# Splitting one DMA-issuing queue into three in an eight-core attention and Hadamard-FFN block

## What was changed

The three kinds of transfers that SyncE issued in the middle stage now come from three engines. GpSimd issues the pieces' loads, at the head of a phase, ahead of its casts of that phase; the wait for the sums and casts that empty the buffer goes with the issue. ScalarE issues the store of a fold, after the eviction and in most places after one more activation. SyncE keeps the loads of W2's slices and of the first pass's result, with nothing else between them. Sizes, buffers, semaphores and arithmetic stay.

```diff
@@ sync
-            def load_piece(q): ...
-            def store_fold(u): ...
-            for q in range(3):
-                load_piece(q)
-            nq = 3
-            for n in range(-1, NPH - 3):
-                while nq < 2 * HT and piece_made(nq - 3)[2] < n:
-                    load_piece(nq)
-                    nq += 1
+            for n in range(NPH - 3):
                 if n == 0:
                     eng.wait_ge(s1_full, s1_tiles)
                     for u in range(4):
                         load_w2(u)
                 if n == F2_AT:
-                    store_fold(NF1 - 1)
                     for v in range(8):
                         load_t1(v)
                 for u in fold_items(n):
-                    if u not in (0, NF1):
-                        store_fold(u - 1)
                     if u < NF1:
                         if u + 4 < NF1:
                             load_w2(u + 4)
                     elif u - NF1 + 8 < NF2:
                         load_t1(u - NF1 + 8)
-                    if u == NF1 + NF2 - 1:
-                        store_fold(u)
@@ gpsimd
+            def load_piece(q):
+                if q == 0:
+                    eng.wait_ge(s1_full, full(("wvo", 1, DT - 1)))
+                if q >= 3:
+                    sums, casts, _ = piece_made(q - 3)
+                    eng.wait_ge(wsum, sums)
+                    eng.wait_ge(wcast, casts)
+                eng.dma_start(out=cols(wst, q % 3, 2048), in_=w13[q]).then_inc(wst_in[q % 3], 16)
+            for q in range(3):
+                load_piece(q)
+            nq = 3
             for it in w_items(-1, POOL_PARTS):
                 cast_piece(it)
             for n in range(NPH):
+                while nq < 2 * HT and piece_made(nq - 3)[2] < n:
+                    load_piece(nq)
+                    nq += 1
                 if n == F1_AT - 1:
                     cast_w2(0)
@@ scalar
+            def store_fold(u):
+                eng.wait_ge(fold_free, u + 1)
+                c, a = u % NF1 // HT, u % HT
+                dst = t1_wr[a, :, :, c * 512:(c + 1) * 512] if u < NF1 else w2x_wr[TT + a, :, c, :]
+                eng.dma_start(out=dst, in_=cols(foldev, u % 4, 512)).then_inc(fold_out[u % 4], 16)
...
+                def store_behind(m):
+                    if m in behind:
+                        store_fold(behind[m])
                 gate = n % 2 == 0
                 copy_product(n, "M3")
                 evict_behind("M3")
                 if gate and n >= 2:
                     store_hid(n - 1)
+                store_behind("M3")
                 evict_behind("M5")
                 if gate:
                     silu(n, "c12")
+                store_behind("M5")
                 copy_product(n, "M4")
                 evict_behind("M4")
                 if gate:
                     silu(n, "c21")
+                store_behind("M4")
                 copy_product(n, "M1")
                 evict_behind("M1")
+                store_behind("M1")
                 evict_behind("M7")
                 if gate:
                     silu(n, "c11")
+                store_behind("M7")
+                if gate:
                     silu(n, "c22")
```

More of the change, by code:

```diff
@@ L356, in _ @@
                 load_wv(1, dt)
[L359 to L366, removed]
             def load_w2(u):
@@ L383, in load_t1 @@
                               in_=s_t1[a * 128:(a + 1) * 128, c * 512:(c + 1) * 512]).then_inc(t1_in[v % 8], 16)
[L385 to L389, removed]
             def load_res(tb, g):
@@ L438, in _ @@
                         load_t1(u - NF1 + 8)
-                    if u == NF1 + NF2 - 1:
-                        store_fold(u)
-            assert nq == 2 * HT
             eng.wait_ge(wsum, len(wsum_no))
```

## What the kernel has to compute

```python
xn = _layernorm(x)                                  # x: 8 x 2048 x 2048, one batch element per core
# attention, 16 heads of 128, rank 64; the scores are the same for all heads
scores = jnp.einsum('hr,bir,bjr->bhij', ones, xn @ Wq.T, xn @ Wk.T)
attn = softmax(scores)
a = (attn @ heads(xn @ Wv.T)) @ Wo.T
# feed-forward, H = 8192, fwht = normalised Walsh-Hadamard transform over H
hidden = fwht(silu(xn @ W1.T) * (xn @ W3.T))
f = hidden @ W2.T
out = x + a + f
```

## The kernel as it stood

| | |
|---|---|
| time, median of 3 runs | 3443.74 us (3435.52 to 3713.84) |
| profiled execution, its own time | 3427.33 us |
| its span on the slowest core | 3425.6 us (cores 3411.8 to 3425.6) |
| granted TensorE clock, by core | 0.992 to 0.995 |
| TensorE matmul busy | 3274.0 us, 96% of the span |
| VectorE / ScalarE / GpSimd busy | 1496.6 / 793.2 / 652.0 us |
| one cast of a W2 slice on GpSimd (L531) | 749 ns, 256 of them |
| one eviction of a fold on ScalarE (L794) | 594 ns, 512 of them |
| from issue to landing: a piece; a fold's store in the first and in the second pass; a W2 slice | 6.7; 6.1 and 4.8; 5.9 us |

### Profiler output for the unedited kernel

The page is one execution under the profiler, slowest core; times in us unless marked ns, Lnnn a source line. Parts: engine busy times, 40 slices in busy tenths (PEclk is TensorE's granted clock), DMA queues, the critical chain, the costliest instruction groups (busy, mean ns, idle before and its releaser), DMA issues.

```text
span 3425.6 us, 47295 instructions; the slowest of 8 cores (3411.8 to 3425.6 us)
## 1 busy us (share of the span) xinstructions
PE 3274.0 (96%) x14928; PEld 1474.9 (43%) x15232; DVE 1496.6 (44%) x2048; ACT 793.2 (23%) x1271; POOL 652.0 (19%) x721
## 2 busy tenths in 40 slices
PE   7999999999999999989999999999999999999999
PEld 3544344444444444434444444444444444444444
DVE  3405725777777766756767676770000000000000
ACT  1522213333333333333434434320000000000000
POOL 3121312444444434311212121210000000000000
PEclk9999999999999999999999999999999999999999
DMA  9653424676767676646565655449778669558553
GB/s 305 218 166 129 163 77 142 190 224 195 224 197 216 200 208 196 197 154 202 184 189 184 190 184 188 155 114 314 218 238 241 191 205 279 181 177 283 181 172 111
DMA packets 288994, 666.49 MB, mean 195 GB/s; under 512 B 61808, under 2 KB 168304, under 8 KB 242160
## 3 DMA queue, kind: packets, MB, share of 16 engines
q1 hardware_dynamic: 241408, 578.91, 54.5%
q10 hardware_dynamic: 44896, 75.61, 6.6%
q0 software_dynamic: 2448, 8.91, 0.7%
HBM read 521.24 MB, written 134.22 MB: 191 GB/s over the span
## 4 chain that ended last, share of the span: by engine, by line
PE 83%; DMA 9%; issue 3%; DVE 3%; POOL 2%; SPq 1%; ACT 0%; DVEq 0%; POOLq 0%; ACTq 0%
PE ps L1013 35%; PE ps L1038 31%; PE ps L922 6%; PE ps L903 5%; DMA s_w2x<-foldev 4%; PE ps L988 3%; DMA w2f<-w 3%; DVE wc L616 1%; DMA arena<-s_w2x 1%; DMA wof<-wo 1%; POOL w2b L531 1%; DVE rt L642 1%; POOL wc L524 1%; PE ps L964 0%; PE ps L951 0%
## 5 line engine op out<-in xcount | busy, mean ns | idle before, releaser
L1038 PE MATMUL ps<-arena 128*128 128x512 bf16 x5017 | 1100.0, 379 | 7.5 <-DMA arena<-s_w2x 2.1
L1013 PE MATMUL ps<-xnT,wc 128*128 128x512 bf16 x4005 | 947.2, 380 | 4.8
L1038 PEld LDWEIGHTS ps<-arena 128*128 128x128 bf16 x5120 | 499.9, 98 | 607.4 <-issue 2.5
L1013 PE MATMUL ps<-xs,wc 128*128 128x512 bf16 x3029 | 729.2, 384 | 11.9 <-POOL w2b L531 6.9
L642 DVE TENSOR_TENSOR rt<-rt,ps 128x512 f32<-128x512 f32 x768 | 515.1, 685 | 501.9 <-PE ps L1013 474.5
L1013 PEld LDWEIGHTS ps<-xnT,wc 128*128 128x128 bf16 x4096 | 397.8, 98 | 480.0 <-issue 5.9
L717 DVE TENSOR_TENSOR outb<-ps,xr 128x1024 f32<-128x1024 f32 x30 | 35.3, 1219 | 1002.7 <-PE ps L1038 1002.7
L1013 PEld LDWEIGHTS ps<-xs,wc 128*128 128x128 bf16 x3072 | 302.1, 99 | 364.1 <-issue 18.3
L616 DVE TENSOR_TENSOR wc<-wst 128x512 bf16<-128x512 f32 x512 | 396.5, 795 | 0.0
L794 ACT ACTIVATE foldev<-ps 128x512 bf16<-128x512 f32 x512 | 304.1, 594 | 311.0 <-PE ps L988 182.5
L522 POOL CAST wc<-wst 128x512 bf16<-128x512 f32 x256 | 196.2, 787 | 823.5 <-PE ps L1013 801.8
(11 more groups left out here) (42 smaller groups left out, 702.3 us busy)
## 6 DMA issues: line engine op xcount, KB each, us to landing
arena<-s_w2x SPq DMA_DIRECT2D x160, 1024.0 KB, 5.7
wst<-w SPq DMA_DIRECT2D x128, 1024.0 KB, 6.7
w2f<-w SPq DMA_DIRECT2D x256, 256.0 KB, 5.9
s_hid<-hout ACTq DMA_DIRECT2D x128, 256.0 KB, 2.8
s_t<-foldev SPq DMA_DIRECT2D x256, 128.0 KB, 6.1
t1b<-s_t SPq DMA_DIRECT2D x256, 128.0 KB, 4.6
s_w2x<-foldev SPq DMA_DIRECT2D x256, 128.0 KB, 4.8
arena<-s_hid SPq DMA_DIRECT2D x32, 1024.0 KB, 11.2
```

Source lines behind the costliest of these rows:

```text
L1013: mm = eng.matmul(bank(PROD.index(m)), wc_part(mat, m, k // 4)[:, (k % 4) * 128:(k % 4 + 1) * 128], cols(xop, k, 512), start=(k == 0), sto ...
L1038: return eng.matmul(bank(blk % 2 * 4 + tt), res_slot(tb, g)[:, k * 512 + tt * 128:k * 512 + (tt + 1) * 128], cols(w2x_slot(n), k, 512), st ...
```

## Measured

Change in run time: -1.2%.

The changed kernel takes 0.9881 times the time of the kernel before (95% interval 0.9852 to 0.991), which is 31 to 51 us less of 3441 us; the ratio itself stands for 41 us. Its two executions with every core at a granted clock of 0.993 or more took 3395.74 and 3397.26 us (the ratio leaves out the other two, in which one die ran at a lower clock and which lift the median to 3482.09 us), and the kernel before took 3418.28 to 3428.49 us in the eight of 25 later executions that had every core at 0.991 or more.

The account below looks back on a forecast made before the run. TensorE was taken to bound the kernel, busy 3274.0 of 3425.6 us, with 90 us of waits as ceiling. -46.5 + 27 gave about -20 us: 3422 us predicted, 8 times in 10 between 3385 and 3465 us.

Parts of the forecast that it names:

- 46.5 us won at the second pass and ahead of it: Middle stage: TensorE's waits for late evictions and for the second pass's first slice go, up to 46.5 us won.
- 27 us lost in the first: First pass: GpSimd's issue ahead of its cast makes folds 1.7 us late in one of four of 64 phases, 27 us.
- all 35.6 us of waits for evictions: At the folds: TensorE's 35.6 us waiting for ScalarE's evictions goes once stores no longer stand behind a piece's load.
- the 10.9 us for the second pass's first slice: Start of second pass: TensorE's single 10.9 us wait goes, since the first loads no longer stand behind the last store.
- a cast of W2 comes 1.7 us late: Folds behind M4, first pass: sum's end at 1033.71, issue 0.53 us and cast 0.75 us make the fold 1.7 us late.
- GpSimd's late casts: At the folds: TensorE's 43.8 us waiting for GpSimd's casts of W2 stays, as their order behind sums needing M2 is untouched.

## Review

### Why the prediction came out right, and which of its steps did not

The forecast was 3422 us, about 20 us less than before: 46.5 us won at the second pass and ahead of it, 27 us lost in the first (from 3443.74 us that sum gives 3424). Measured were 41 us less by the ratio (31 to 51 us) and 28.4 us less by the medians of the cores' spans. Direction and limits held. The mechanism held in part: the order on SyncE was what held up the stores, but what held up the second pass's first loads were two pieces' loads, and not the store ahead of them, as forecast; the forecast left out a gain of 25 us in the first pass, and did not see that GpSimd, while it waits, no longer slows VectorE. That the total came near the measured one is in part luck.

The main cause, outright, is one moved wait. A piece's load, with its wait for VectorE's last sum of a phase, stood in SyncE's program order ahead of the fold's loads and stores; now it stands in GpSimd's. The gap (from the last fold of the first pass, phases 2 to 65, to the first fold of the second, from phase 67 on) and the second pass took 745.7 us together before and 710.1 us after, 708.2 us with the pieces' loads alone moved to GpSimd, and 738.1 us with the stores alone moved to ScalarE, where the time did not change measurably (ratio 0.9977, 0.9942 to 1.0012).

The moved wait acts twice, and two further kernels take the parts separately. With one queue on SyncE and only the pieces' place in its order changed, the two stretches took 722.7 us, 23.0 us less than before; this is the price of the order on SyncE. With SyncE's order as it was and only a wait added on GpSimd that issues nothing, they took 731.0 us, 14.7 us less; this is the price of GpSimd's computing while VectorE ends its phase. With both, still on one queue, they took 708.0 us, 37.7 us less, the sum of the two. The whole change, with 35.6 us, has nearly all of it. In the second pass the two parts weigh about the same (11.9 and 14.3 us); the gap moved with the order alone.

"Behind M5" below means TensorE's waits at the fold that follows product M5 in a phase. All times in us, stage lengths as medians of eight cores in one profiled execution, waits on core 1; "falls" counts the stretches in the first pass in which the granted clock stood at half its level, lowest and highest of the cores.

| kernel | first pass | gap | second pass | wait for `t1b` | behind M7, 2nd pass | behind M5, 2nd pass | behind M3, 1st pass | behind M4, 1st pass | falls |
|---|---|---|---|---|---|---|---|---|---|
| before | 895.5 | 26.9 | 718.8 | 10.8 | 19.7 | 13.7 | 10.9 | 1.5 | 5 to 8 |
| the change | 899.1 | 15.8 | 694.3 | 0 | 0 | 13.6 | 0 | 10.8 | 7 to 8 |
| stores alone on ScalarE | 896.2 | 26.4 | 711.7 | 10.3 | 0 | 30.2 | 5.2 | 0.4 | 1 to 11 |
| pieces alone on GpSimd | 899.0 | 15.8 | 692.4 | 0 | 0 | 13.5 | 0 | 10.8 | 8 |
| one queue, pieces later in its order | 873.2 | 15.8 | 706.9 | 0 | 0 | 26.9 | 0 | 0 | 0 to 2 |
| the same, and GpSimd waits | 872.5 | 15.8 | 692.2 | 0 | 0 | 13.7 | 0 | 0 | 0 to 1 |
| GpSimd waits, nothing else | 878.0 | 26.5 | 704.5 | 10.3 | 14.8 | 8.7 | 1.2 | 0 | 0 to 4 |
| the change, issue one cast later | 870.1 | 15.8 | 693.8 | 0 | 0 | 13.5 | 0 | 0 | 0 to 1 |

- **The forecast: all 35.6 us of waits for evictions go, because the stores no longer stand behind a piece's load.** Mis-sized, and half the mechanism was missed. The waits behind M7 were of that kind and went, 19.7 us on core 1: there ScalarE's eviction of the fold before, behind M1, had waited for a store (28.3 us in all). Those behind M5, 13.7 us on the same core, stayed when no store was in the way: there ScalarE is late because VectorE is late. With the stores alone moved they grew to 30.2 us and with one queue in a better order to 26.9 us; that they stayed at 13.6 us with the change is due to GpSimd's wait, which in the one-queue kernel brought them from 26.9 to 13.7 us.
- **The forecast: the 10.9 us for the second pass's first slice go, since its load no longer stands behind the last store.** It went, for another reason. With the stores alone moved, and so no store ahead of that load, the wait was still 10.3 us; with the pieces alone moved it was gone. The diff shows a store right ahead of that load; the program order has two pieces' loads ahead of both, and the profile's chain of waits ahead of that load goes through one of them to VectorE's sums.
- **The forecast: a cast of W2 comes 1.7 us late in one phase of four of the first pass, 16 x 1.7 = 27 us.** Right place, right number of times, wrong size: 16 waits, 10.8 us, 0.68 us each. The 1.7 us took the end of VectorE's sum from the trace before, where that sum took 1.75 us beside GpSimd's addition and ended 0.43 us behind the fold's turn; in the changed kernel, where GpSimd was waiting, it took 0.69 us and ended 1.28 us ahead of the fold's turn, which is its start less its wait. Issue and cast then took longer than forecast, 1.95 us from the end of the sum to the fold against 1.28. The waiting time alone is not the price: with GpSimd's issue one cast later the 16 waits were gone and the first pass was 29.0 us shorter (870.1 against 899.1 us). 10.8 us of that are the waits, about 13 us are eight fewer falls of TensorE's granted clock to half its level, at 1.64 us each (eight matmuls took 3.53 us behind one and 1.89 us without); the other 5 us are not accounted for. So the 27 us are near the price of the issue's place, by luck: less than half of it is the wait that the forecast had in mind.
- **The forecast: GpSimd's late casts stay.** So for those behind M1, 39.7 us before and 39.8 after on core 1. The waits behind M3, 10.9 us, did go, a gain that the forecast left out. They were gone with only the order on SyncE changed, and down to 1.2 us with only GpSimd's wait added. Before, the loads of W2's slices stood behind a piece's load on SyncE; GpSimd's wait for them, whole span of the slowest core, before and after:

```profile
POOL w2b L531 <- DMA w2f<-w: 340.4, 93, 75.6
...
POOL w2b L513 <- DMA w2f<-w: 13.3, 6, 3.1
```

Where GpSimd issues one cast later, and so without the new waits behind M4, the first pass is 25.4 us shorter than before (870.1 against 895.5 us). That is what the forecast had at nothing, and the issue ahead of the cast gave it back: 29.0 us, which leaves the 3.6 us by which the first pass grew.

By stretches: the gap and the second pass were forecast 46.5 us shorter and came out 35.6 us shorter; the first pass was forecast 27 us longer and came out 3.6 us longer. That the ratio says 41 us and the median spans 28.4 us lies in the executions of the kernel before on which the ratio rests (3435.52 to 3443.74 us, against 3427.33 us of the profiled one).

The number of queues is not the cause. With one queue and its order changed the time was 0.9883 times that of before (0.9834 to 0.9932), with three 0.9881 times (0.9852 to 0.991). First pass, gap and second pass add up to 1595.9 us with one queue reordered and to 1609.2 us with three; with GpSimd's wait added to the one queue they come to 1580.5 us, with three queues and the issue one cast later to 1579.7 us. The Trainium skill, DMA: Bandwidth & Descriptors, section "Issuing engines are not separate DMA queues", says that issuing from several engines only saves the sequencer's time; those two ratios agree with it. What the three queues changed is which waits stand ahead of which issue.

What decides whether the clock falls behind a wait of 2.09 us is open. These 16 waits behind M1 are the same in the changed kernel and in the one with the later issue; the falls are seven or eight on a core against none or one. In TensorE's waits of the first pass the two differ by the 16 of 0.68 us behind M4. Over the kernels of the table more falls go with more waits behind M3 and M4: none to two where there are none. That is a correlation; no run shows why a short wait elsewhere should matter.

### What to carry to other kernels

When an engine issues several streams of transfers in one program order, write down for each issue which wait ends last ahead of it, its own or a neighbour's; a stream whose buffers come free late belongs behind the others or on another engine, and moving it within one queue can give as much as another queue. When a wait is moved to an engine that computes, ask both what it delays there and whom that engine disturbs less while it waits: here the wait alone, with no transfer moved, shortened the median core by 29.0 us, as much as the whole change (28.4 us). And put such a wait behind the work that the critical engine needs next: one cast earlier or later was worth 29 us of the first pass, of which the waits themselves were 10.8 us.

### What the runs showed of the hardware that was not expected

- VectorE and GpSimd slow each other. VectorE's product of two SBUF operands took 1.57 us beside GpSimd's addition and 0.69 us without it, and that addition took 1.70 us where the shortest took 1.26. VectorE's operations of the same size with one operand in PSUM kept a mean of 0.685 us in every kernel and never took more than 0.69 us, those beside a GpSimd operation included. The Trainium skill, SBUF — State Buffer, section "Who interferes with whom", says that a VectorE instruction with two SBUF inputs contends with a GpSimd instruction that reads SBUF, and that one with at most one SBUF input, outside the 2-port modes, does not; the trace agrees.
- The clock fell after short waits, but not after all of them. In the changed kernel the row of the stretches (us, then busy times of PE, PEld, DVE, ACT and POOL with the number of instructions, granted clock, DMA share, GB/s) gives 0.56 behind a wait of 2.09 us; in the kernel with GpSimd's issue one cast later it gives 1.00 behind an equal one:

```profile
1011.00:1014.50 3.50, 3.41 (x9) 1.31 (x10) 0.49 (x1) 0.60 (x1) 1.52 (x2) 0.56 0.32 90
```

```profile
996.70:1000.20 3.50, 3.49 (x17) 1.67 (x18) 1.52 (x3) 1.19 (x2) 2.06 (x3) 1.00 0.43 115
```

  The lower level is 1.2 of 2.4 GHz; nearly the whole stretch ran there, with 9 matmuls in it against 17. Such falls set the cores of one kernel apart: with the stores alone moved, the core with one fall in the first pass went through it in 877.8 us, the core with eleven in 907.9 us. Of the 30.1 us between them ten falls at 1.64 us are 16 us, and 11 us are longer waits behind M3 and M4 (14.3 against 3.0 us).
- An issue of 1 MB on GpSimd shows as 0.557 us, the mean of 128, but at one of the late casts (phase 36, core 6) 1.18 us passed from the end of VectorE's sum to the start of GpSimd's cast behind the issue. The pieces landed in 7.6 us at the median, from SyncE in 6.7 us.
